# A conditioned transformer block: norm rows on another queue, partition sums folded to 64 partitions, transfers reordered

### What is the reference?

```python
def film(x, cond, w, b):
    scale, shift = split(cond @ w + b, 2)
    return x * (1.0 + scale[:, None, :]) + shift[:, None, :]

h = film(rmsnorm(x, norm1_w), cond, film1_w, film1_b)
Q, K, V = h @ q_w + q_b, h @ k_w + k_b, h @ v_w + v_b
attn = softmax(einsum('bnd,bmd->bnm', Q, K) * 512 ** -0.5)
x = x + (einsum('bnm,bmd->bnd', attn, V) @ proj_w + proj_b)
h = film(rmsnorm(x, norm2_w), cond, film2_w, film2_b)
out = x + (gelu(h @ mlp_w1 + mlp_b1) @ mlp_w2 + mlp_b2)     # hidden size 2048
```

### What was edited?

The first two rows of the first norm are stored and loaded by GpSimd's own queue, on semaphores of their own. The loads of the value and projection weights follow one another, and the FiLM coefficients are made after those weights' high parts. The key terms are folded from 128 to 64 partitions by one addition on VectorE; the high part goes to partitions 0 to 63 of one tile and the low part to 64 to 127, and one product with ones sums both. The squares are treated alike, and their product stands one block product later in the MLP. GpSimd waits for five key steps in a group instead of four. A token block is loaded ahead of the first pair's hn, the weights of the second FiLM one group later, and two warm-up products are left out.

```diff
-WARM_UP = 11
+WARM_UP = 9
...
-        key_bias, key_lo = at(92, "key_bias", [P, TOK]), at(92, "key_lo", [P, TOK], F32R)
-        key_hi = at(94, "key_hi", [P, TOK], F32R)
+        key_bias = at(92, "key_bias", [P, TOK])
+        key_halves = at(94, "key_halves", [P, TOK], F32R)
...
@@ sync
             def load_norm1_row(m):
-                sp.wait_ge(rstd_stored, 16 * m + 16)
+                sp.wait_ge(rstd_stored, 16 * (m - 1))
...
             for k in range(KD):
                 if k == 2:
                     load_xT(0)
-                    norm1_to_row(0)
-                if k == KD - 1:
-                    load_norm1_row(0)
                 sp.dma_start(wvT_sb[:, k, :], wvT[tokens(k), :]).then_inc(vp_loaded[k], 16)
                 sp.dma_start(wp_sb[:, k, :], wp[tokens(k), :]).then_inc(vp_loaded[k], 16)
...
             load_x_tok(2)
-            norm1_to_row(1)
-            load_norm1_row(1)
             load_x_tok(3)
...
-                if n == CHUNKS:
-                    load_hn(0)
-                    sp.dma_start(f2w_sb[:], f2w.rearrange("(k p) n -> p k n", p=P)).then_inc(loaded["f2w"], 16)
                 if n == 12:
                     norm2_to_row(0)
                     load_norm2_row(0)
                 if n + 4 <= LAST:
                     load_x_tok(n + 4)
+                if n == CHUNKS:
+                    load_hn(0)
+                if n == CHUNKS + 1:
+                    sp.dma_start(f2w_sb[:], f2w.rearrange("(k p) n -> p k n", p=P)).then_inc(loaded["f2w"], 16)
...
@@ gpsimd
-            for m in range(3):
+            for m in range(2):
                 norm1(m)
+                pool.wait_ge(rstd_done, m + 1)
+                nc.gpsimd.dma_start(rs[m].rearrange("(p j) -> p j", p=P), rstd[:]).then_inc(first_rstd_stored, 16)
+                pool.wait_ge(first_rstd_stored, 16 * m + 16)
+                nc.gpsimd.dma_start(norm1_row[m][:], rs[m:m + 1, :].broadcast_to([P, TOK])
+                                     ).then_inc(first_row_loaded, 16)
+            norm1(2)
...
-                    pool.wait_ge(key_done, KD * (n + 2))
+                    pool.wait_ge(key_done, (KD + 1) * (n + 2))
...
@@ tensor
-                product(pT, [(ones_r[:], key_hi[:]), (ones_r[:], key_lo[:])], key_row_full)
+                product(pT, [(ones_r[:], key_halves[:])], key_row_full)
...
-                    product(into[f], [(ones_r[:], hi[:, t]), (ones_r[:], lo[:, t])], stat_full if f == 1 else None)
+                    product(into[f], [(ones_r[:], halves[:, t])], stat_full if f == 1 else None)
...
-                        if q == "P6" and jj == 2 and p < PAIRS - 1:
+                        if q == "P7" and jj == 2 and p < PAIRS - 1:
...
@@ scalar
-                nc.scalar.copy(key_hi[:], key_bias[:]).then_inc(key_hi_done, 1)
+                nc.scalar.copy(key_halves[0:HALF_P, :], key_bias[0:HALF_P, :]).then_inc(key_hi_done, 1)
...
-                nc.scalar.copy(hi[:], squares[:, 0, :]).then_inc(sq_hi_done, 1)
+                nc.scalar.copy(halves[0:HALF_P, :], squares[0:HALF_P, 0, :]).then_inc(sq_hi_done, 1)
...
-                if k == 1:
-                    film1_coefs()
+            film1_coefs()
...
-                    if jj == 1 and more:
-                        sums_high(p + 1, sq_mlp, sq_hi_mlp)
...
                     gelu(gelu21, x21, jj, x21[:, jj, :], HALF + jj)
+                    if jj == 1 and more:
+                        sums_high(p + 1, sq_mlp, sq_halves_mlp)
...
@@ vector, key_terms
+                dve.wait_ge(key_done, (KD + 1) * n + KD)
+                dve.tensor_tensor(kb[0:HALF_P, :], kb[0:HALF_P, :], kb[HALF_P:P, :], ALU.add).then_inc(key_done, 1)
+                dve.wait_ge(key_done, (KD + 1) * n + KD + 1)
...
@@ key_low
-                dve.tensor_tensor(key_lo[:], key_bias[:], key_hi[:].bitcast(F32), ALU.subtract).then_inc(key_lo_done, 1)
+                dve.tensor_tensor(key_halves[HALF_P:P, :], key_bias[0:HALF_P, :], key_halves[0:HALF_P, :].bitcast(F32),
+                                  ALU.subtract).then_inc(key_lo_done, 1)
...
+            def fold_squares(m, squares):
+                dve.wait_ge(sq_added, 4 * m + 3)
+                dve.tensor_tensor(squares[0:HALF_P, 0, :], squares[0:HALF_P, 0, :], squares[HALF_P:P, 0, :],
+                                  ALU.add).then_inc(sq_added, 1)
+                dve.wait_ge(sq_added, 4 * m + 4)
...
                     if jj == 1 and more:
-                        sums_low(p + 1, sq_mlp, sq_hi_mlp, sq_lo_mlp)
+                        fold_squares(p + 1, sq_mlp)
                     dve.wait_ge(slot_done, up_slot(p, jj, "P3"))
                     join_up(up_c12, x12[:, jj, :], "P3", s, u2)
                     if jj == 0 and more:
                         add_squares(p + 1, sq_mlp)
+                    if jj == 1 and more:
+                        sums_low(p + 1, sq_mlp, sq_halves_mlp)
```

More of the change, by code:

```diff
@@ L27 @@
 P = 128
+HALF_P = 64
 EPS = 1e-6
@@ L118, in cond_block_kernel @@
         sq_mlp = at(80, "sq_mlp", [P, KD, PAIR])
-        sq_hi_mlp, sq_lo_mlp = at(84, "sq_hi_mlp", [P, PAIR], F32R), at(88, "sq_lo_mlp", [P, PAIR], F32R)
+        sq_halves_mlp = at(84, "sq_halves_mlp", [P, PAIR], F32R)
         hn = at(96, "hn", [P, KD, PAIR])
@@ L172, in cond_block_kernel @@
         sq_attn = at(112, "sq_attn", [P, KD, PAIR])
-        sq_hi_attn, sq_lo_attn = at(116, "sq_hi_attn", [P, PAIR], F32R), at(120, "sq_lo_attn", [P, PAIR], F32R)
+        sq_halves_attn = at(116, "sq_halves_attn", [P, PAIR], F32R)
         tmix_attn = [at(4 * i, f"tmix_attn{i}", [P, 2, TOK]) for i in range(3)]
@@ L247, in cond_block_kernel @@
         wk_loaded, wq_loaded, wpT_loaded = (sem(n) for n in ("wk_loaded", "wq_loaded", "wpT_loaded"))
-        wk_bq_done, wq_bk_done, wp_bv_done, attn_col_done = (
-            sem(n) for n in ("wk_bq_done", "wq_bk_done", "wp_bv_done", "attn_col_done"))
+        bias_cols_done = sem("bias_cols_done")
+        first_rstd_stored, first_row_loaded = sem("first_rstd_stored"), sem("first_row_loaded")
         one_plus_done, film1_bias_done, bq_bk_done = (sem(n) for n in ("one_plus_done", "film1_bias_done", "bq_bk_done"))
@@ L521, in norm1 @@
                 pool.wait_ge(summed, GB * m + GB)
-                wait_used(pool, rstd_stored, 16 * m)
+                if m > 2:
+                    pool.wait_ge(rstd_stored, 16 * (m - 2))
                 nc.gpsimd.tensor_tensor(rstd[:], sumsq[:], eps_sum[:].broadcast_to([P, GB]),
@@ L575, in _ @@
                         if n == 0 and i == 4:
-                            pool.wait_ge(wk_bq_done, KD)
-                            pool.wait_ge(wq_bk_done, KD)
+                            pool.wait_ge(bias_cols_done, KD)
+                            pool.wait_ge(bias_cols_done, 2 * KD)
                         split_weights(n, i)
@@ L675, in output, with sum_features @@
                 mm.then_inc(out_full, 1)
-            def sum_features(m, hi, lo, into):
+            def sum_features(m, halves, into):
                 pe.wait_ge(sq_hi_done, m + 1)
@@ L789, in _ @@
                     pe.wait_ge(bias_done, n + 1)
-                    sum_features(0, sq_hi_attn, sq_lo_attn, sums_attn)
+                    sum_features(0, sq_halves_attn, sums_attn)
                 v_product(n, 2)
@@ L825, in _ @@
                         up(p, jj, q)
-                        if q == "P6" and jj == 2 and p < PAIRS - 1:
+                        if q == "P7" and jj == 2 and p < PAIRS - 1:
                             pe.wait_ge(gelu11, HALF * p + 2)
                             pe.wait_ge(up_u2, HALF * p + 2)
-                            sum_features(p + 1, sq_hi_mlp, sq_lo_mlp, sums_mlp)
+                            sum_features(p + 1, sq_halves_mlp, sums_mlp)
                 for q in DOWN_ORDER:
@@ L872, in key_high @@
             def key_high(n):
-                act.wait_ge(key_done, KD * n + KD)
+                act.wait_ge(key_done, (KD + 1) * n + KD + 1)
                 wait_used(act, key_row_full, n)
-                nc.scalar.copy(key_hi[:], key_bias[:]).then_inc(key_hi_done, 1)
+                nc.scalar.copy(key_halves[0:HALF_P, :], key_bias[0:HALF_P, :]).then_inc(key_hi_done, 1)
             def keep_g(n, j):
@@ L896, in squares_of_pair, with sums_high @@
                     nc.scalar.activation(into[:, k, :], hn[:, k, :], ACT.Square).then_inc(sq_done, 1)
-            def sums_high(m, squares, hi):
-                act.wait_ge(sq_added, 3 * m + 3)
-                nc.scalar.copy(hi[:], squares[:, 0, :]).then_inc(sq_hi_done, 1)
+            def sums_high(m, squares, halves):
+                act.wait_ge(sq_added, 4 * m + 4)
+                nc.scalar.copy(halves[0:HALF_P, :], squares[0:HALF_P, 0, :]).then_inc(sq_hi_done, 1)
             def keep_sums(m, source):
@@ L961, in _ @@
             sum_squares(1)
-            act.wait_ge(wk_bq_done, KD)
+            act.wait_ge(bias_cols_done, KD)
             for j in range(KD - 1):
@@ L1019, in _ @@
                     if n == 10:
```

(46 more changed lines are left out.)

### Where does the old version spend its time?

The page is one execution under the profiler, slowest core; times in us unless marked ns, Lnnn a source line. Parts: engine busy times, 40 slices in busy tenths (PEclk is TensorE's granted clock), DMA queues, the critical chain, the costliest instruction groups (busy, mean ns, idle before and its releaser), DMA issues.

```text
span 1754.1 us, 23184 instructions
## 1 busy us (share of the span) xinstructions
PE 1746.5 (100%) x8310; PEld 1467.6 (84%) x8310; DVE 1268.4 (72%) x1743; ACT 890.5 (51%) x1498; POOL 196.0 (11%) x202
## 2 busy tenths in 40 slices
PE   9999999999999999999999999999999999999999
PEld 7888888888888888888888888888888888888887
DVE  5878888556665887588588768858866885885477
ACT  6645445545554554455465445546544554653344
POOL 0467676000000000000000000000000000000000
PEclk9999999999999999999999999999999999999999
DMA  9577787732237678668867876876787787677676
GB/s 330 166 269 289 251 300 277 262 101 88 79 120 216 192 261 272 201 219 269 243 190 265 269 202 220 271 243 190 264 267 203 224 269 239 192 240 245 194 228 203
DMA packets 202323, 395.83 MB, mean 226 GB/s; under 512 B 24161, under 2 KB 28257, under 8 KB 200161
## 3 DMA queue, kind: packets, MB, share of 16 engines
q1 hardware_dynamic: 202208, 394.34, 69.2%
HBM read 331.25 MB, written 62.98 MB: 225 GB/s over the span
## 4 chain that ended last, share of the span: by engine, by line
PE 93%; DMA 3%; DVE 1%; POOL 1%; ACT 1%; SPq 0%; issue 0%; POOLq 0%; DVEq 0%
PE psum L703 35%; PE psum L723 23%; PE psum L591 12%; PE psum L731 12%; PE psum L631 3%; PE psum L632 3%; PE psum L673 3%; PE psum L636 3%; DMA x_tok<-x_dram 1%; DMA wd_scratch<-w_out 1%; POOL w_out L561 1%; DMA rs_scratch<-rstd 0%; DVE h L1099 0%; PE psum L605 0%; PE psum L664 0%
## 5 line engine op out<-in xcount | busy, mean ns | idle before, releaser
L703 PE MATMUL psum<-op_hi_P,ring 128*128 128x512 f32 x1792 | 552.0, 389 | 0.0
L723 PE MATMUL psum<-stage_hi,ring 128*128 128x512 f32 x1784 | 440.6, 389 | 0.0
L703 PEld LDWEIGHTS psum<-op_hi_P,ring 128*128 128x128 f32 x1792 | 336.2, 188 | 69.6
L723 PEld LDWEIGHTS psum<-stage_hi,ring 128*128 128x128 f32 x1784 | 334.9, 188 | 69.4
L938 ACT CAST stage_hi<-x 128x1024 fp32r<-128x1024 f32 x224 | 235.4, 1054 | 235.2 <-PE psum L723 223.0
L703 PE MATMUL psum<-op_lo_P,ring 128*128 128x512 f32 x896 | 348.6, 389 | 0.0
L1316 DVE TENSOR_TENSOR stage_lo<-x,stage_hi 128x1024 fp32r<-128x1024 f32 x224 | 273.5, 1224 | 72.4 <-ACT stage_hi L938 72.1
L922 ACT ACTIVATE x<-x,vecs 128x512 f32<-128x512 f32 x192 | 138.1, 723 | 283.9 <-DVE x L1303 283.8
L731 PE MATMUL psum<-stage_lo,ring 128*128 128x512 f32 x892 | 238.4, 389 | 0.0
L703 PEld LDWEIGHTS psum<-op_lo_P,ring 128*128 128x128 f32 x896 | 168.2, 188 | 34.8
L731 PEld LDWEIGHTS psum<-stage_lo,ring 128*128 128x128 f32 x892 | 167.5, 188 | 34.7
(11 more groups left out here) (168 smaller groups left out, 2244.5 us busy)
## 6 DMA issues: line engine op xcount, KB each, us to landing
ring<-wu_scratch SPq DMA_DIRECT2D x448, 256.0 KB, 3.0
ring<-wd_scratch SPq DMA_DIRECT2D x448, 256.0 KB, 2.9
x_tok<-x_dram SPq DMA_DIRECT2D x16, 1024.0 KB, 9.7
xT_in<-xT_dram SPq DMA_DIRECT2D x16, 1024.0 KB, 8.8
x2T_scratch<-xT_in SPq DMA_DIRECT2D x32, 512.0 KB, 3.6
hn<-x2T_scratch SPq DMA_DIRECT2D x32, 512.0 KB, 5.4
xres<-x2T_scratch SPq DMA_DIRECT2D x32, 512.0 KB, 4.5
out_dram<-xres SPq DMA_DIRECT2D x31, 512.0 KB, 4.4
```

What stands on the lines that cost most here:

```text
L703: mm = pe.matmul(to, wt, b, start=q in FRESH and t == 0, stop=t == len(steps) - 1, skip_group_check=True)
L723: mm = pe.matmul(bank(q, dt), a[:, dt, part, :], stage_hi[r][:, e, :], start=q in FRESH and ss == 0 and e == 0 and part == 0, stop=False, ...
```

### How long did it take before?

| | before |
|---|---|
| time, median of three runs | 1755.91 us (1755.18 to 1756.6) |
| time of the profiled execution | 1755.86 us |
| its span | 1754.1 us |
| TensorE busy, matmuls | 1746.5 us (100%), 8310 instructions |
| VectorE busy | 1268.4 us (72%) |
| ScalarE busy | 890.5 us (51%) |
| GpSimd busy | 196.0 us (11%) |
| bytes moved | 395.83 MB, 226 GB/s on average |
| chain that ended last, share of TensorE | 93% |

### What did the forecast say?

TensorE was taken to bound the kernel, busy 1746.5 of 1754.1 us. The terms gave 1755.9 - 7.3 - 2.1 - 0.5 - 0.7 = 1745.3 us, taken as 1745.8 us, with a range of 1743 to 1750 us.

### Did it help?

The kernel needs nearly the same time, 0.44% less.

The changed kernel takes 1748.51 us (median of five runs, 1747.21 to 1749.19) against 1755.91 us before: 7.4 us less, a ratio of 0.9956 with a 95% interval of 0.9945 to 0.9968. The profiled execution took 1747.36 us; its span is 1745.6 us, 8.5 us less than before.

The account below looks back on a forecast made before the run.

Parts of the forecast that it names:

- Products: Key rows and feature sums on TensorE: 32 products of 512 columns leave at 0.228 us each, 7.3 us, the surest term.
- The stall at 330 us: TensorE idles 0.75 us while ScalarE waits for a token block behind the hn loads; loading it first returns about 0.7 us.
- The start: TensorE's idle 1.29 and 0.79 us close with the row on GpSimd's queue and loads no longer held: 2.1 us.
- warm-up products: At the start of TensorE's stream: two fewer of them save about 0.5 us.
- VectorE's order: At the start, VectorE scales x ahead of the last value weights' low parts; named beside the 2.1 us gap, no own size.
- The fold: 16 folds on VectorE and one per pair; VectorE is busy 24.1 of 30 us, so under 1 us each should fit.
- the way to 1761 us: Fold delays a freed bank or the key row; TensorE waits about 1 us in each of 16 groups; slower: 0.03.
- the allowance for a gap that closes only in part: At the start: the forecast was taken as 1745.8 us instead of the sum's 1745.3 us.

### Why the time came out as predicted, and which step failed

The forecast was 1745.8 us, with a range of 1743 to 1750; 1748.51 us was measured. The main cause of the gain is the 32 products with ones that left TensorE's stream: 7.3 of the 8.5 us by which the profiled execution's span became shorter. The remaining 1.27 us is a stall at 330 us that reordered loads closed. The gain forecast at the start did not come.

- Products. Forecast: 32 products of 512 columns at 0.228 us, 7.3 us. Held. TensorE's stretch from the twelfth to the sixteenth group fell from 119.54 to 118.63 us, four products, and from there to the end, with the MLP, from 1232.36 to 1229.22, fourteen. With each product issued twice in the changed kernel the same stretches took 119.53 and 1232.41 us, all of it back. In the Trainium skill, the page "TensorE: Matmul & The Clock Gate", section "Back-to-back issue gap", gives 512/2.4 + 2.5 ns, about 216 ns, for a single product of 512 columns at full clock, and about 131 ns for one in a sustained stream; the 0.2275 us measured here in the stream lies a little above the first and far above the second, and the measurement decides. A product with ones over the stacked high and low halves takes the slot of one of the former two, so the fold saves a whole product.
- The stall at 330 us. Forecast: 0.7 us, by TensorE's idle time of 0.75 us in that window. The mechanism was right and the term too small: 1.27 us. The other 0.5 us stands in TensorE's busy records, 67.47 us in these two groups against 66.50 after, where two products fewer explain 0.46. With the loads of the first pair's hn and of the second FiLM's weights put back ahead of the token block, ScalarE waited 6.1 us for the block again and the two groups took 1.64 us longer. The order matters more once the stream is shorter: the kernel before with only the low parts' products left out spent 3.14 us there and gained 5.2 us in all, not 7.3.
- The start. Forecast: the gap of 2.1 us closes, since the row goes by GpSimd's queue and the loads are no longer held, and 0.5 us more comes from fewer warm-up products. This step failed: the gap was 2.5 us and the first group's attention came 0.03 us sooner than its one product explains. On GpSimd's queue the roots' store fell from 8.14 to 5.86 us. But SyncE no longer paused for the row, so its loads filled the DMA engines while the row was under way (390 GB/s from 24 to 28 us, 121 before): the row's load rose from 4.63 to 7.00 us, and the scaling began at 28.92 us in place of 28.94. With the second token block held until the row had landed the load took 4.22 us, in one execution. The 0.5 us for the warm-up products was counted on top of a gap that ends with the row, and could not be gained there: TensorE did begin earlier, at 5.39 us in place of 6.24, but its first 24 products took 6.64 us in place of 6.23 (5.80 in another trace with the same start, so this varies between executions), and it waited 0.4 us longer for the same row. The Trainium skill, page "DMA: Bandwidth & Descriptors", section "Queues, rings and completion order", says that each DMA engine takes turns between the queues that have work, packet by packet. The 7.00 us under a backlog, and 4.22 us with it held, agree with that: here the queue of its own gave the row's load a share and no precedence.
- The forecast also named VectorE's order, the scaling of x ahead of the last weights' low parts, as a reason for the gap. It is a part of it: with the scaling behind all low parts TensorE waited 2.4 us one step further, before the first group's products, and the first group's attention came 1.1 to 1.4 us sooner than in the two traces of the changed kernel.
- The fold. Forecast: it fits into VectorE's slack, with a loss of 1 us in each group as the way to 1761 us. Held: the 16 folds of the key terms take 0.69 us each and the eight of the squares 1.22 us, and the four groups from the twelfth to the sixteenth became shorter by all of their products, 0.91 us.

The sum without the start is 1755.9 - 7.3 - 1.27 = 1747.3 us, the time of the profiled execution (1747.36). The median is 1.2 us above that. From the forecast to the median the start makes 2.6 us more, the stall 0.6 us less, the allowance for a gap that closes only in part 0.5 us less, and the median's distance from the sum 1.2 us more: 2.7 us. That the time stayed inside the range although the start gave nothing is thus in part luck. Executions whose mean granted clock is 1.000 took 1747.2 to 1747.6 us, those below 1748.5 to 1750.9. In one execution of the changed kernel with each product with ones issued twice, and in one of the kernel before with the low parts' products left out, the wait at the start was 4.3 and 2.8 us long and was followed by a stretch at clock 0.50, 1.2 GHz; the 24 products in it took 7.09 and 7.29 us in place of 5.69. The Trainium skill, page "TensorE: Matmul & The Clock Gate", section "What's actually happening", has an idle engine at 1.2 GHz by default, and the 0.50 agrees. That the higher runs of the changed kernel are of this kind is likely and not shown, as none of them left a trace. The kernel before has executions below 1.000 too, so how much of the median's difference they make stays open.

### What carries over to other kernels?

On an engine that never waits, count instructions by their slot in the stream: two products over 128 partitions, folded to 64 each and stacked into one, cost half, if the other engines have room for the fold. A transfer that the first work waits for may gain nothing from a queue of its own while a backlog of loads shares the same DMA engines: here the store became 2.3 us shorter and the load behind it 2.4 us longer. Hold the backlog, or start the transfer sooner. Before pricing a gap, follow the chain one step past it: the next consumer may take the wait over. And read what a stall costs from the time between two events that both kernels have, as the idle records showed 0.75 of 1.27 us here.

### What was not expected of the hardware?

After an idle stretch of 2.8 to 4.3 us of TensorE the granted clock was seen at 0.50 in two executions, and at 1.00 throughout in others after 1.9 to 2.8 us; each fall cost about 1.4 to 1.6 us here. The subtraction that makes the key's low part on VectorE took 0.68 to 0.69 us outside the groups 2 to 9, on 128 partitions before as on 64 after, with 512 elements per partition in both. In the groups 2 to 9, where GpSimd sums and splits the MLP's weights, it took 1.51 to 1.67 us before and 0.69 to 1.56 us after. That the two engines' work gets in each other's way there is likely and not shown, as no run parted them.
